# Rewriting the DMA stores and replicating loads of the mamba row tensors as fewer, wider transfers

**Profile.** How to read it: one execution, slowest core, us unless ns; L and a number is a source line. 1 busy time by engine, 2 the same in 40 slices (tenths; PEclk the granted TensorE clock), 3 DMA queues, 4 the chain that set the end, 5 groups by cost and what they waited for, 6 DMA issues and landing times. The chain is left out here.

```text
span 6356.5 us, 107059 instructions
## 1 busy us (share of the span) xinstructions
PE 5285.5 (83%) x40130; PEld 3688.7 (58%) x40130; DVE 4743.2 (75%) x7338; ACT 3823.0 (60%) x9223; POOL 222.9 (4%) x239
## 2 busy tenths in 40 slices
PE   5788888888888888888888888888888888888875
PEld 3556655665655665656566556566556566556543
DVE  2578777777787777787777787777787777777775
ACT  3466656666656666556666556666556666556653
POOL 0000000000000000000000000000000000000000
PEclk8789888889888889888889888888888888888877
DMA  2221112221112221112211212211112211112210
GB/s 65 57 57 41 54 37 58 56 58 42 54 34 61 55 55 45 54 34 57 59 46 48 56 39 56 61 46 48 49 46 56 61 46 47 43 51 56 59 42 9
DMA packets 150364, 317.18 MB, mean 50 GB/s; under 512 B 31008, under 2 KB 98744, under 8 KB 141648
## 3 DMA queue, kind: packets, MB, share of 16 engines
q1 hardware_dynamic: 149968, 310.84, 18.3%
HBM read 267.69 MB, written 42.99 MB: 49 GB/s over the span
## 5 line engine op out<-in xcount | busy, mean ns | idle before, releaser
L1345 DVE TENSOR_TENSOR_SCAN second<-second 128x1024 f32<-128x1024 f32 x512 | 1159.5, 2280 | 300.5 <-ACT second L1022 297.4
L1022 ACT ACTIVATE second<-second,anew 128x255 f32<-128x255 f32 x2048 | 860.7, 505 | 46.9 <-DVE second L1345 41.0
L1338 DVE TENSOR_TENSOR second<-second 128x1024 f32<-128x1024 f32 x512 | 612.3, 1217 | 103.3 <-PE ybank L652 71.1
L1351 DVE TENSOR_TENSOR second<-second 128x1024 f32<-128x1024 f32 x512 | 616.3, 1214 | 2.3
L1051 ACT ACTIVATE third<-bank,xnm 128x256 f32<-128x256 f32 x1024 | 395.2, 482 | 271.0 <-DVE xnm L1392 267.6
L652 PE MATMUL ybank<-second,sumi 128*32 128x256 f32 x4096 | 402.0, 482 | 155.9 <-DVE second L1360 119.4
L414 PE MATMUL bank<-ident,x 128*128 128x128 f32 x640 | 141.0, 373 | 449.9 <-issue 312.6
L414 PEld LDWEIGHTS bank<-ident,x 128*128 128x128 f32 x640 | 100.3, 190 | 491.4 <-issue 348.4
L1392 DVE TENSOR_REDUCE xnm<-bank 128x4 f32<-128x1024 f32 x256 | 306.6, 1218 | 75.6 <-PE bank L687 75.6
L1181 DVE TENSOR_REDUCE nmx<-bank 128x2 f32<-128x512 f32 x256 | 175.6, 686 | 209.9 <-PE bank L463 207.3
L697 PE MATMUL bank<-ident,third 128*128 128x128 f32 x2048 | 315.2, 315 | 8.1 <-ACT third L1051 8.0
(11 more groups left out here) (289 smaller groups left out, 11663.5 us busy)
## 6 DMA issues: line engine op xcount, KB each, us to landing
second<-dt_rows SPq DMA_DIRECT2D x512, 128.0 KB, 3.0
second<-dx_rows SPq DMA_DIRECT2D x512, 128.0 KB, 3.5
first<-in_wproj SPq DMA_DIRECT2D x32, 1024.0 KB, 4.8
first<-in_wcols SPq DMA_DIRECT2D x32, 1024.0 KB, 5.3
second<-bc_rows SPq DMA_DIRECT2D x256, 128.0 KB, 3.0
dt_rows<-second SPq DMA_DIRECT2D x128, 128.0 KB, 2.4
dx_rows<-second SPq DMA_DIRECT2D x128, 128.0 KB, 2.5
x<-in_x SPq DMA_DIRECT2D x33, 256.0 KB, 2.9
```

The lines of the kernel that those rows point to most:

```text
L1022: last = A(dA[k % 2][:, g, 1:T], dtR[ct % 2][:, g, 1:T], ACT.Exp, scale=anew[:, 4 * ct + g, ng:ng + 1])
L1338: TTn(hs[k % 2], dxR[ct % 2], brep[:, ng, :].unsqueeze(1).to_broadcast([P, 4, T]), ALU.mult).then_inc(sig("dBx_ready"), 1)
L1345: dve.tensor_tensor_scan(flat, dA[k % 2].rearrange("p g t -> p (g t)"), flat, 0.0, ALU.mult, ALU.add).then_inc(sig("scanned"), 1)
L1351: TTn(hs[k % 2], hs[k % 2], crep[:, u % NP, :].unsqueeze(1).to_broadcast([P, 4, T]), ALU.mult).then_inc(sig("hc_ready"), 1)
```

**Old kernel.**

| | before |
|---|---|
| median time of 3 runs | 6356.46 us (6355.92 to 6358.38) |
| time of the profiled execution | 6358.38 us |
| span of the profiled execution | 6356.5 us |
| TensorE busy | 5285.5 us (83%) |
| VectorE busy | 4743.2 us (75%) |
| ScalarE busy | 3823.0 us (60%) |
| mean granted TensorE clock | 0.848 |
| DMA queue of SyncE (q1) | 149968 packets, 310.84 MB, 18.3% of 16 engines |

**Task.**

```python
def step(h, inp):
    dt_t, B_t, C_t, x_t = inp
    dA = jnp.exp(dt_t[..., None] * A[None])
    dBx = dt_t[..., None] * B_t[:, None, :] * x_t[..., None]
    h = dA * h + dBx
    y_t = jnp.sum(h * C_t[:, None, :], axis=-1)
    return (h, y_t)
```

**Patch.** Each tile of `dt` and of `dt * x` is loaded with one transfer over all 128 partitions, whose source is broadcast four times along a new outermost dimension, instead of four transfers to 32 partitions each. The stores are cut by tile (`ct`, 128 partitions of 1 KB each) instead of by group of channels (`g`, 32 partitions of 4 x 1 KB each): four transfers of 128 KB per tensor, as before. The layout in DRAM and in the on-chip memory is unchanged, and the numbers waited for on the semaphores follow the new counts of transfers.

```diff
--- before.py
+++ after.py
@@ -1015,7 +1015,7 @@
                             u = int(s[7:])
                             k, ct, ng = nth(steps, u), u // NP, u % NP
                             if ng == 0 and u < CUT:
-                                act.wait_ge(sig(f"dt_loaded{ct % 2}"), 64 * (ct // 2 + 1))
+                                act.wait_ge(sig(f"dt_loaded{ct % 2}"), 16 * (ct // 2 + 1))
                             if k >= 2:
                                 act.wait_ge(sig("scanned"), k - 1)
                             for g in range(4):
@@ -1332,7 +1332,7 @@
                             if u == 0:
                                 dve.wait_ge(sig("bc_loaded"), 128)
                             if ng == 0 and u < CUT:
-                                dve.wait_ge(sig(f"dx_loaded{ct % 2}"), 64 * (ct // 2 + 1))
+                                dve.wait_ge(sig(f"dx_loaded{ct % 2}"), 16 * (ct // 2 + 1))
                             if k >= 2:
                                 dve.wait_ge(sig("y_summed"), k - 1)
                             TTn(hs[k % 2], dxR[ct % 2], brep[:, ng, :].unsqueeze(1).to_broadcast([P, 4, T]),
@@ -1615,9 +1615,8 @@
                     def rep(ct):
 
                         for v, d, n in ((dtR, dtd, "dt"), (dxR, dxd, "dx")):
-                            for q in range(NP):
-                                sp.dma_start(v[ct % 2][32 * q:32 * q + 32, :, :], d[0, ct, :, :, :])\
-                                    .then_inc(sig(f"{n}_loaded{ct % 2}"), 16)
+                            sp.dma_start(v[ct % 2], d[:, ct, :, :, :].to_broadcast([4, 32, 4, T]))\
+                                .then_inc(sig(f"{n}_loaded{ct % 2}"), 16)
 
                     for s in steps:
                         if s == "attn0_x":
@@ -1652,10 +1651,10 @@
 
                             for v, d, n in ((dtF, dtd, "dt"), (cvF, dxd, "dx")):
                                 sp.wait_ge(sig(n + "_ready"), 1)
-                                for g in range(4):
-                                    sp.dma_start(d[0, :, :, g, :].rearrange("c d t -> d c t"),
-                                                 v[32 * g:32 * g + 32, :, :]).then_inc(sig("rows_stored"), 16)
-                            sp.wait_ge(sig("rows_stored"), 8 * 16)
+                                for ct in range(JI):
+                                    sp.dma_start(d[0, ct, :, :, :].rearrange("d g t -> g d t"), v[:, ct, :])\
+                                        .then_inc(sig("rows_stored"), 16)
+                            sp.wait_ge(sig("rows_stored"), 2 * JI * 16)
                             rep(0)
                             rep(1)
                         elif s in ("mamba_y0", "mamba_y1"):
@@ -1693,7 +1692,7 @@
                     if second:
                         for n in ("dt", "dx"):
                             for i in range(2):
-                                sp.wait_ge(sig(f"{n}_loaded{i}"), 128)
+                                sp.wait_ge(sig(f"{n}_loaded{i}"), 32)
                     if third:
                         sp.wait_ge(stored, 16)
                     sp.wait_ge(arrived, 4)
```

**Effect.** The edit cost 5.9% of the run time.

The changed kernel took 6745.1 us in the median (6667.63 to 6762.74) against 6356.98 us of the kernel before (6355.92 to 6358.38): 388 us more, a ratio of 1.0594 with a 95% interval of 1.0522 to 1.0668. The profiled execution has a span of 6757.4 us (before: 6356.5), so the traces have to account for 401 us.

A forecast was written before the change was run, and what follows sets the result against it. VectorE, in program order, waits for the second replicated tile behind SyncE's stores and loads, now on 4 engines. About 15 us late at some 31 places makes 475 us, little recovered: 6830 us, range 6620 to 7060.

The forecast's parts named there:

- What bounds: At the recurrence's first product: VectorE, in program order, behind SyncE's serial stores, landing and loads, has about 2 us of slack.
- Four engines: Only 4 of 16 DMA engines share each store and load, as the DRAM side's outermost dimension goes from 32 to 4.
- Fewer issues: On SyncE's queue, 24 of 32 load issues per batch element go; for tile 0 about 2.6 of 3.5 us.
- the store's term: 1 MB of stores on 4 engines, 262 KB each: 15 us at 17 GB/s, 2 us to land, 3069 to 3086.
- The load's term: Tile 0's loads on 4 engines, 262 KB each at 25 GB/s: 10.5 us and 2, ending 3098.5 instead of 3083.2.
- Little of the lateness would be recovered: At VectorE's first product, about 15 us late at some 31 places: 475 us, little of it recovered.

**Why the prediction was right.**

The time on record was 6830 us with a range of 6620 to 7060; 6745.1 us was measured. The direction and the mechanism held; two terms of the sum were mis-sized, in opposite directions.

The main cause: with an outermost dimension of 4 on the DRAM side, each store and each load ran on 4 of the 16 DMA engines (during the loads 25.7% of their time and 98 GB/s, against 86.3% and 215 GB/s for the same loads before). The replicated tile of `dt * x` therefore landed about 13 us after VectorE was ready for it in each turn, and VectorE, which works in order, stood still: 412.5 us over the run, where it had been 5.3, for a loss of 388 us.

- *What bounds.* The prediction said that VectorE had about 2 us of slack at its first product of the recurrence, behind a serial chain of stores, their landing and loads on SyncE's queue. It held: the product moved from 15.5 to 28.4 us after the first store. With the kernel before and all its transfers in their old form, but the loads delayed by 15.6 us through more stores ahead of them, VectorE waited 13.8 us a turn, which makes the slack 1.8 us, and the loss was close to that of the change (401 us).
- *Four engines.* The prediction took this from the outermost size, which no row of the kernel before showed. It held for stores and for loads: with only the stores changed the kernel took 6511.79 us, with only the loads changed 6546.95, each on about a quarter of the engines' time. With the loads' outermost size at 2 the queue fell to 12.7% of the engines' time and the kernel took 6897.29 us although each transfer was smaller. The Trainium skill, "DMA: Bandwidth & Descriptors", section "Rules for kernel authors", states the case itself: a leading broadcast of c copies confines a transfer to at most c engines. The trace agrees, 4 copies with 25.7% and 2 copies with 12.7%.
- *Fewer issues.* The prediction had 2.6 us of issuing saved for tile 0. Issuing its loads fell from 3.5 to about 1.1 us. This shortened nothing, as it is part of a chain that became nearly 15 us longer (12.8 us of waiting and the slack).
- *The size of the store's term was off.* The prediction had 17 us from the start of the drain to landing, at 17 GB/s on each engine, and so 18.4 us from the first store to the first load. Measured: 13.7 us, at 90 GB/s / 4 = 22.5 GB/s an engine. The 15.8 GB/s that it had worked out for a busy engine was that of an engine among 16; with four in use, each moved more.
- *The load's term was a little short.* 12.5 us predicted, 14.7 us measured. The rate was right (98 / 4 = 24.5 GB/s, predicted 25), which makes 10.7 us for 1 MB; issue and landing took the other 4, not 2. The two errors cancel in part: 15 us of lateness predicted, 12.8 measured.
- *Little of the lateness would be recovered, the prediction said. That was wrong for single turns and nearly right in the sum.* Turns of the changed kernel with the same wait came out at different lengths. The windows of two turns next to each other in the changed kernel, then of one turn before the change (us, busy us of PE, PEld, DVE, ACT and POOL, with instructions; then the granted clock, the DMA share, GB/s):

```profile
3218.98:3416.91 197.93, 160.71 (x1254) 112.10 (x1254) 147.73 (x229) 119.09 (x288) 6.64 (x6) 0.88 0.15 49
3416.91:3624.83 207.92, 172.54 (x1254) 119.47 (x1254) 148.04 (x229) 119.30 (x288) 6.64 (x6) 0.82 0.14 46
```

```profile
3022.85:3213.99 191.14, 162.87 (x1254) 113.89 (x1254) 148.08 (x229) 119.11 (x288) 6.63 (x6) 0.86 0.19 51
```

VectorE waits 12.8 us at the product in the first and 12.4 in the second. The first turn is only 6.8 us longer than before: 6 us of the wait are made good later in the turn. A part of that is TensorE, busy 2.2 us less at a clock of 0.88 than at 0.86; the rest is probably work that the other engines had done ahead, which no run measured by itself. The second is 16.8 us longer: with the clock at 0.82 the same 1254 matmuls keep TensorE busy 11.8 us more. Shorter windows show where the two part: 10 us each, one in the stall, one with the end of the stall in it and one behind it, first for the shorter turn and then for the longer one.

```profile
3278.98:3288.98 10.00, 4.48 (x53) 3.01 (x52) 0.47 (x2) 4.81 (x13) 0.00 (x0) 0.90 0.26 86
3288.98:3298.98 10.00, 6.73 (x82) 4.27 (x82) 6.72 (x6) 5.61 (x13) 0.00 (x0) 0.76 0.26 103
3298.98:3308.98 10.00, 8.97 (x56) 6.62 (x56) 9.07 (x13) 7.24 (x16) 0.00 (x0) 1.00 0.06 24
```

```profile
3476.91:3486.91 10.00, 4.40 (x53) 3.00 (x52) 0.39 (x2) 5.17 (x14) 0.00 (x0) 0.90 0.25 87
3486.91:3496.91 10.00, 7.41 (x81) 4.41 (x82) 7.16 (x6) 5.60 (x14) 0.00 (x0) 0.67 0.26 103
3496.91:3506.91 10.00, 10.00 (x34) 6.14 (x33) 6.52 (x7) 5.17 (x13) 0.00 (x0) 0.58 0.06 21
```

In the stall TensorE is busy 4.48 and 4.40 us of the 10. Behind it, the clock is back at 1.00 in the one turn while it stays at 0.58, much of the stretch at the lower level of 1.2 GHz, in the other, where the matmuls fall behind (34 against 56 in 10 us) and VectorE is busy 6.52 us instead of 9.07. The Trainium skill, "TensorE: Matmul & The Clock Gate", section "Part 1: The HAM clock gate (the "warmup" mystery)", has the clock follow how busy TensorE has been, between 1.2 and 2.4 GHz. The trace agrees in so far as the clock is lower at the end of the gap than ahead of it (0.76 and 0.67, where it was 1.00 in the 10 us before the stall); but much the same gap was followed by 1.00 in one turn and by 0.58 in the other. Over 28 turns the mean is 5701.71 / 28 = 203.6 us against 5359.90 / 28 = 191.4, so 12.2 us a turn for a wait of some 12.5: what was recovered and what went with the lower clock about cancelled. The same shows between executions of the changed kernel: 6667.63 us at a mean granted clock of 0.848, 6762.74 at 0.832. At 0.848, the clock of the kernel before, the loss is 311 us and not 388. What decides in a given turn whether the clock comes back early is left open.

**What to carry to other kernels.**

Before merging transfers, look at the outermost dimension of both sides as the instruction has it; here only the DRAM side was made small. Four transfers of 32 partitions each (about 1.8 us of issuing) were far better than one of 128 with 4 copies outermost (0.5 us), since the first kept nearly all of the 16 DMA engines busy and the second 4. A DMA share that falls while the bytes stay is no sign of relief; read it in the stretch of the transfer itself, where a flat share of about 25% or 12.5% points to 4 or 2 engines. And price a late tile by the slack at its first user in program order, here 1.8 us, which the total of waits (5.3 us in 6356) did not show.

**What was unexpected of the hardware.**

- Where few engines were in use, each moved more: loads with 4 KB rows moved 24.5 GB/s an engine with 4 engines (98 / 4) and 24 with 2 (48 / 2), against 215 / (0.863 x 16) = 15.6 GB/s for a busy one of 16. Going from 16 engines to 4 cost a factor of 2.2 in throughput and not 4. Whether the number of engines in use is the reason is open: the kernel before also moves the bytes in four times as many transfers, and in the 8 us of its loads that give the 215 GB/s, 200 of 619 packets are under 512 B, against 12 of 491 in the changed kernel's 20 us.
- SyncE's queue itself was held up when the transfers ran on few engines. A load's issue took 0.42 us before. With outermost size 4 the fourth load in a row took 3.66 us in one turn, and more than 2 us in 24 of 32; with size 2 the third and fourth pairs took 11.08 and 9.81 us in one turn. The four stores of `dt * x`, with as many bytes each as before, took 4.55 us to issue where it was 1.91, so it isn't the size of a transfer.
- A stall of 11 to 13 us on VectorE went with turns 7 to 17 us longer, and one of 6 us, with only the loads changed, with turns 0 to 10 us longer. The shortest turns had TensorE's granted clock at 0.88 or 0.89, the longest at 0.82 or 0.83.
